# The last batch of a two-softmax cross-attention kernel: first scores of both halves together, and a new order of its output and share work

## The chip, the cores and the metric

The kernel runs on 8 cores of one Trainium2 chip, each with four of the 32 batches. The cores don't exchange anything. The metric is the device time of the slowest core in microseconds (us), the median of several runs.

## The reference

For each batch, `x` is 128 x 320 and the context 128 x 192; the last 4 rows of the context are the `ca` tokens.

```python
query = x @ Wq;  keyt = enc @ Wk;  valt = enc @ Wv          # enc: the first 124 rows of the context
hs = _mha(query, keyt, valt)                                # 8 heads of 40
ca_q1 = einsum('btc,th->bch', ca, Wq_ca)[:, indices, :]     # 128 query rows from the 4 tokens
ca_hs1 = _mha(ca_q1, x, x)
ca_q2 = ca_hs1 @ Wq;  ca_k2 = ca @ Wk_ca;  ca_v2 = ca @ Wv_ca
ca_hs2 = _mha(ca_q2, ca_k2, ca_v2)                          # 4 keys per head
out = (hs + ca_hs2) @ Wout + b_out + x
```

`_mha` is softmax attention with the scale 40 ** -0.5.

## The kernel before

There are three attentions for each batch `b`. **A** is the main one (`hs`), **B** the one over `x` (`ca_hs1`), **C** the small one on B's result (`ca_hs2`), whose scores are called shares. Heads are worked in two halves, `u` = 0 and 1 (the even and the odd heads): half 0 lies in rows 0 to 63 of a 128-row tile and half 1 in rows 64 to 127, four pairs of heads side by side. Numbers are split into high and low parts so that products keep their precision.

Each engine has its own program, written by hand as a list of calls; order is program order on each engine, and semaphores are the only ties. The first three batches share a loop; the last (`b = B - 1` = 3) has lists of its own, in which the remaining work of batch 2 is woven. The steps of that last stage, with the lines at which the trace shows them:

- TensorE: `scores_A` (L636, first scores of A into `s_bank[u]`), `transpose_maxima` (L582), `shifted_scores_B` (L593), `transpose_scores_A` (L645, into `t_bank[u]`, waits for `shifted`), `apply_probs_B` (L606), `transpose_hs` (L674, waits for `hs_made`), `transpose_probs_C` (L625, waits for `p3n_made`), `scores_C` (L614), `apply_probs_A` (L661, waits for `p_split`), `put_out_high`, `put_out_low` and `put_out_C` (L690 to L706): the output product, in parts.
- VectorE: `max_A` (L1047) and `shift_A` (L1080) on the scores; `split_probs_A` (L1086) for the low parts of the probabilities; `sums_A` (L1093) and `normalise_A` (L1098), which make `hs`; `low_hs` (L1105, L1107); the work on shares, `sums_C`, `weigh_shares_C`, `add_shares_C` (L1115, L1119, L1124), `max_C` (L1129), `shift_C` (L1133), `add_probs_C` (L1138), `invert_sums_C` (L1142), `normalise_C` (L1148, makes `p3n`), `low_probs_C` (L1155); `add_residual` (L1161), which makes the output tile `y`.
- ScalarE: `exp_A` (L853 and L856), `exp_C` (L892), and copies at L793: `copy_out_B` (`outT`), `round_hs` (`o_h`), `copy_probs_C` (`p3T`).
- GpSimd: in batch 3 only `split_values` and `add_bias` (L439), the latter for batches 2 and 3 one behind the other.
- SyncE stores `y` batch by batch as `y_added` comes.

The banks of the last two outputs are `s_bank[1]` (batch 2) and `r1` (batch 3), and `transpose_probs_C` of both goes to `s_bank[0]`.

Of the kernel before, what the change touches and what calls it, by code (L numbers as in the profile page):

```python
# [301 lines left out]
def xattn_kernel(nc, x, xT, cT, c_rows, caT, wq, wk, wv, wkca, wvca, wqT, wout, bias, const, out, vw_parts):  # L302
# [3 lines left out]
    with ctx:  # L306
# [160 lines left out]
        def _(pe):  # L467
# [129 lines left out]
            def apply_probs_B(b):  # L597

                pe.wait_ge(s.expB_made, 2 * (b + 1))
                pe.wait_ge(s.x_loaded[b], 16)  # L600
                pe.wait_ge(s.c_filled, b + 1)
                if b == 0:
                    pe.wait_ge(s.g_placed, 3)
                for ch in range(PAIRS):
                    for u in range(2):
                        last = mm(m.b_bank[slot_rows(u), ch * S:(ch + 1) * S], m.x[:, b, 2 * ch + u, :],  # L606
                                  m.pB[:, u, ch, :], start=True, stop=True)
                last.then_inc(s.pvB_made, 1)

            def scores_C(b):  # L610

                pe.wait_ge(s.outT_copied, b + 1)
                for ch in range(PAIRS):
                    last = mm(m.b_bank[:, ch * 2 * SUMS:(ch + 1) * 2 * SUMS], m.outT[:, ch * S:(ch + 1) * S],  # L614
                              m.g[:, b, ch, :, :].rearrange("p j n -> p (j n)"), start=True, stop=True)
                last.then_inc(s.shares_made, 1)

            def transpose_probs_C(b):
                pe.wait_ge(s.p3n_made, b + 1)
                if b < B - 2:  # L620
                    pe.wait_ge(s.hs_made, b + 1)
                else:
                    pe.wait_ge(s.shifted, 2 * B - 1)
                    pe.wait_ge(s.p3T_split, b)
                nc.tensor.transpose(p3T_bank[b][0:NP3, 384:512], m.p3n[:, :], m.ident[:, :]).then_inc(s.p3T_made, 1)  # L625

            def scores_A(b, slots):

                pe.wait_ge(s.qT_copied, b + 1)
                pe.wait_ge(s.k_copied, 2 * (b // 2) + 2)  # L630
                at = (b % 2) * S
                for ch in range(PAIRS):
                    for u in slots:
                        if ch == 0:
                            pe.wait_ge(s.maxB_made, 2 * b + u + 1)
                        last = mm(m.s_bank[u][:, ch * SE:(ch + 1) * SE], m.qT[slot_rows(u), b % 2, ch, :],  # L636
                                  m.kT[slot_rows(u), b // 2, ch, at:at + SE], start=True, stop=True)
                        if ch == PAIRS - 1:
                            last.then_inc(s.sA_made, 1)

            def transpose_scores_A(b, u):
                pe.wait_ge(s.shifted, 2 * b + u + 1)
                pe.wait_ge(s.expB_made, 2 * b + u + 1)
                for ch in range(PAIRS):
                    last = nc.tensor.transpose(m.t_bank[u][0:SE, ch * S:(ch + 1) * S], m.shift[:, u, ch, :],  # L645
                                               m.ident[:, :])
                last.then_inc(s.tA_made, 1)
# [17 lines left out]
            def transpose_hs(b):  # L665
                pe.wait_ge(s.hs_made, b + 1)
                if b < B - 1:
                    wait(pe, s.y_added, b)
                    pe.wait_ge(s.k_copied, min(b + 3, 4))
                else:  # L670
                    pe.wait_ge(s.v_copied, B)
                bank = hsT_bank[b]
                for k in range(NX):
                    last = nc.tensor.transpose(bank[:, k * S:(k + 1) * S], whole_chunk(m.hs[:, :], k), m.ident[:, :])  # L674
                last.then_inc(s.oT_made, 1)

            def put_out_high(b):

                if b == 0:
                    pe.wait_ge(s.wout_zeroed, 1)  # L680
                    pe.wait_ge(s.wout_split, 2)
                pe.wait_ge(s.o_rounded, b + 1)
                if b < B - 2:
                    pe.wait_ge(s.o_split, 2 * (b + 1))
                elif b == B - 2:
                    pe.wait_ge(s.shifted, 2 * B)
                else:
                    pe.wait_ge(s.o_split, 2 * b)
                for k in range(NX - 1):
                    mm(y_bank[b][:, 0:H], m.o_h[:, b % 2, k, :], m.wout_h[:, k, :], start=(k == 0), stop=False)  # L690
                    mm(y_bank[b][:, 0:H], m.o_h[:, b % 2, k, :], m.wout_l[:, k, :], start=False, stop=False)
# [9 lines left out]
            def put_out_C(b):  # L701

                pe.wait_ge(s.p3T_split, b + 1)
                if b == 0:
                    pe.wait_ge(s.vw_placed, 16 * len(V2_PARTS))
                mm(y_bank[b][:, 0:H], m.p3T[:, :], m.vw[:, b, :], start=False, stop=True).then_inc(s.y_made, 1)  # L706
# [58 lines left out]
            scores_B(b)  # L765
            project_values(b)
            apply_probs_A(b - 1, 0)
            scores_A(b, [0])
            transpose_maxima(b)
            apply_probs_A(b - 1, 1)  # L770
            shifted_scores_B(b)
            scores_A(b, [1])
            transpose_scores_A(b, 0)
            apply_probs_B(b)
            transpose_scores_A(b, 1)
            transpose_hs(b - 1)
            transpose_probs_C(b - 1)
            scores_C(b)
            apply_probs_A(b, 0)
            apply_probs_A(b, 1)  # L780
            put_out_high(b - 1)
            transpose_hs(b)
            put_out_low(b - 1)
            put_out_C(b - 1)
            transpose_probs_C(b)
            put_out_high(b)
            put_out_low(b)
# [3 lines left out]
        def _(act):  # L791
# [58 lines left out]
            def exp_A(b, u):  # L850
                act.wait_ge(s.tA_made, 2 * b + u + 1)
                wait(act, s.p_split, 2 * (b - 1) + u + 1)
                nc.scalar.activation(m.pA[0:SE, u, :, :], blocks(m.t_bank[u], SE, PAIRS), ACT.Exp  # L853
                                     ).then_inc(s.expA_made, 1)
                wait(act, s.pvA_made, 2 * (b - 1) + u + 1)
                nc.scalar.activation(m.p_hi[0:SE, u, :, :], blocks(m.t_bank[u], SE, PAIRS), ACT.Exp  # L856
                                     ).then_inc(s.p_hi_made, 1)
# [41 lines left out]
            def round_hs(b):  # L899
                act.wait_ge(s.oT_made, b + 1)  # L900
                copy(m.o_h[:, b % 2, :, :], blocks(hsT_bank[b], 128, NX), s.o_rounded)

            def copy_out_B(b):
                act.wait_ge(s.pvB_made, b + 1)
                wait(act, s.shares_made, b)
                copy(m.outT[:, :], m.b_bank[:, :], s.outT_copied)
# [53 lines left out]
            exp_B(b, 1)  # L960
            exp_C(b - 1)
            exp_A(b, 0)
            copy_out_B(b)
            exp_A(b, 1)
            copy_probs_C(b - 1)
            round_hs(b - 1)
            exp_C(b)
            round_hs(b)
            copy_probs_C(b)
# [2 lines left out]
        def _(dve):  # L972
# [80 lines left out]
            def high_maxima(b):  # L1053

                dve.wait_ge(s.maxB_made, 2 * (b + 1))
                wait(dve, s.maxT_made, b)
                if b == 0:
                    dve.wait_ge(s.max_zeroed, 1)
                v.tensor_copy(m.max_parts[:, :, 0:PAIRS], m.maxB[:, :, :]).then_inc(s.max_hi_made, 1)
# [57 lines left out]
            def weigh_shares_C(b):  # L1117
                dve.wait_ge(s.recB_made, b + 1)
                v.tensor_tensor(m.shares[:, :, :], shares[:, :, 0:HT], over(m.recB[:, :], HT), ALU.mult  # L1119
                                ).then_inc(s.weighted, 1)  # L1120
# [137 lines left out]
            b = B - 1  # L1258
            max_B(b, 1)
            high_maxima(b)  # L1260
            weigh_shares_C(b - 1)
            low_maxima(b)
            add_shares_C(b - 1)
            fill_queries(b)
            max_A(b, 0)
            max_C(b - 1)
            shift_A(b, 0)
            shift_C(b - 1)
            max_A(b, 1)
            sums_A(b - 1)  # L1270
            shift_A(b, 1)
            add_probs_C(b - 1)
            normalise_A(b - 1)
            invert_sums_C(b - 1)
            normalise_C(b - 1)
            split_probs_A(b, 0)
            split_probs_A(b, 1)
            sums_C(b)
            weigh_shares_C(b)
            add_shares_C(b)  # L1280
            sums_A(b)
            max_C(b)
            normalise_A(b)
            shift_C(b)
            low_hs(b - 1)
            add_probs_C(b)
            low_probs_C(b - 1)
            invert_sums_C(b)
            normalise_C(b)
            low_hs(b)  # L1290
            low_probs_C(b)
            add_residual(b - 1)
            add_residual(b)


# [80 lines left out]
```

## Time and profile before

| | us |
|---|---|
| median of 3 runs (74.93 to 75.58) | 74.98 |
| profiled execution, slowest core | 74.45 |
| its span, first to last instruction (core 1) | 72.6 |
| spans of the other cores | 71.3 to 72.4 |
| TensorE busy in the span | 64.2 (88%) |
| VectorE busy | 50.8 (70%) |
| ScalarE busy | 41.2 (57%) |
| GpSimd busy | 26.9 (37%) |
| the chain of work that ended last, share of TensorE, VectorE, DMA | 55%, 21%, 10% |

The span is the time between the first and the last instruction of one core; the profiled execution's time is 1.85 us more. Busy shares are means over the whole span. All times of rows are from the start of the span of core 1, unless a row's heading names another core.

### The profile page before, as it was taken

The page shows a single profiled execution, that of the slowest core. Times are in us where ns is not written, and L with a number is a line of the kernel's source. Part 1 is how long each engine was busy: PE and PEld are TensorE (multiplying, and loading weights), DVE is VectorE, ACT ScalarE, POOL GpSimd, SP SyncE. Part 2 cuts the span into 40 slices and gives each one's busy share as a digit, 9 for nine tenths or more (in the row PEclk, how much of TensorE's full clock was granted, in tenths as well). Part 3 has the DMA queues.
Part 4 walks back from the last instruction along what each step waited for, and adds up shares of the span by engine and source line. Part 5 has one row for each costly group of instructions (what it writes and reads, how often), then busy time and mean ns, then how long its engine had stood idle before and what let it go on. Part 6 is the DMA issues. An engine that isn't in the chain of part 4 may idle for free.

```text
span 72.6 us, 1731 instructions; the slowest of 8 cores (71.3 to 72.6 us)
## 1 busy us (share of the span) xinstructions
PE 64.2 (88%) x620; PEld 53.6 (74%) x620; DVE 50.8 (70%) x142; ACT 41.2 (57%) x97; POOL 26.9 (37%) x47
## 2 busy tenths in 40 slices
PE   4978636999999999899999999999999998996940
PEld 1325216998899998798977998978997996893720
DVE  3063249375769998409999833999957899799950
ACT  5252448535093858997359973439990477823100
POOL 5995000000647210288490476354066466000000
PEclk9999999999999999999999999999999999999996
DMA  0968999999982000005162002000003000000023
GB/s 5 234 143 260 286 240 241 259 288 295 384 320 78 5 0 0 0 0 179 29 170 86 0 0 99 0 0 0 0 0 98 6 0 0 0 9 0 0 74 107
DMA packets 4608, 7.07 MB, mean 97 GB/s; under 512 B 840, under 2 KB 3016, under 8 KB 4600
## 3 DMA queue, kind: packets, MB, share of 16 engines
q1 hardware_dynamic: 4600, 6.96, 33.4%
q8 instruction: 5, 0.08, 0.5%
q14 instruction: 3, 0.02, 0.2%
HBM read 5.98 MB, written 0.98 MB: 96 GB/s over the span
## 4 chain that ended last, share of the span: by engine, by line
PE 55%; DVE 21%; DMA 10%; issue 4%; SPq 3%; ACT 2%; DVEq 0%
DMA wk<-in_wk 10%; PE s_bank L636 6%; PE r L473 5%; PE t_bank L645 4%; PE r L537 4%; DVE maxA L1047 4%; PE a_bank L661 4%; PE b_bank L614 3%; PE r L474 3%; PE b_bank L606 3%; DVE shift L1080 3%; PE a_bank L548 2%; PE s_bank L575 2%; SPq L340 2%; PE r L476 2%
## 5 line engine op out<-in xcount | busy, mean ns | idle before, releaser
L445 POOL TENSOR_TENSOR p_lo<-pA,p_hi 124x512 f16<-124x512 f32 x6 | 7.0, 1165 | 11.6 <-ACT p_hi L856 10.6
L1047 DVE TENSOR_REDUCE maxB<-s_bank 128x4 f32<-128x512 f32 x8 | 5.3, 679 | 2.2 <-PE s_bank L575 2.1
L419 POOL TENSOR_TENSOR x_l<-xT,x_h 128x256 fp32r<-128x256 f32 x3 | 2.2, 732 | 11.8 <-ACT x_h L793 11.6
L1047 DVE TENSOR_REDUCE maxA<-s_bank 128x4 f32<-128x496 f32 x8 | 5.3, 664 | 1.0 <-PE s_bank L636 1.0
L636 PE MATMUL s_bank<-kT,qT 64*128 64x124 f32 x64 | 5.7, 284 | 0.0
L848 ACT ACTIVATE pB<-t_bank 128x512 f32<-128x512 f32 x8 | 4.3, 592 | 2.0 <-PE t_bank L593 2.0
L1080 DVE TENSOR_TENSOR shift<-s_bank,maxA 128x496 f32<-128x496 f32 x8 | 5.4, 670 | 0.0
L645 PE MATMUL t_bank<-ident,shift 128*124 128x128 f32 x32 | 4.9, 276 | 0.3 <-DVE shift L1080 0.3
L636 PEld LDWEIGHTS s_bank<-kT,qT 64*128 64x128 f32 x64 | 4.8, 187 | 0.3 <-issue 0.2
L1025 DVE SCALAR_TENSOR_TENSOR m_st<-r,const 128x512 bf16<-128x512 f32 x4 | 3.0, 751 | 2.9 <-PE r L537 2.8
L853 ACT ACTIVATE pA<-t_bank 124x512 f32<-124x512 f32 x8 | 4.7, 592 | 0.3 <-PE t_bank L645 0.3
L856 ACT ACTIVATE p_hi<-t_bank 124x512 f16<-124x512 f32 x8 | 4.8, 597 | 0.0
L432 POOL TENSOR_TENSOR v_lo<-v_res,v_mid 124x320 bf16<-124x320 f32 x4 | 3.1, 772 | 3.9 <-ACT v_mid L793 3.9
L711 PE MATMUL s_bank<-warm 128*128 128x512 bf16 x8 | 3.6, 631 | 1.0 <-DVE warm L974 1.0
L429 POOL TENSOR_TENSOR v_res<-v_nat,v_hi 124x320 f32<-124x320 f32 x4 | 3.1, 769 | 3.7 <-ACT v_nat L793 3.6
L661 PE MATMUL a_bank<-v_hi,p_hi 124*128 124x41 bf16 x32 | 4.4, 182 | 0.0
L606 PE MATMUL b_bank<-pB,x 128*64 128x128 f32 x64 | 4.4, 278 | 0.0
L661 PE MATMUL a_bank<-v_mid,p_lo 124*128 124x41 bf16 x32 | 4.4, 181 | 0.0
L661 PE MATMUL a_bank<-v_hi,p_lo 124*128 124x41 bf16 x32 | 4.4, 180 | 0.0
L661 PE MATMUL a_bank<-v_lo,p_hi 124*128 124x41 bf16 x32 | 4.4, 180 | 0.0
L661 PE MATMUL a_bank<-v_mid,p_hi 124*128 124x41 bf16 x32 | 4.4, 180 | 0.0
L645 PEld LDWEIGHTS t_bank<-ident,shift 128*124 128x124 f32 x32 | 3.6, 139 | 0.6 <-DVE shift L1080 0.5
(192 smaller groups left out, 214.7 us busy)
## 6 DMA issues: line engine op xcount, KB each, us to landing
x<-in_x SPq DMA_DIRECT2D x4, 256.0 KB, 9.6
xT<-in_xT SPq DMA_DIRECT2D x4, 192.0 KB, 8.3
out<-y SPq DMA_DIRECT2D x4, 160.0 KB, 1.9
wq<-in_wq SPq DMA_DIRECT2D x3, 176.0 KB, 4.3
cT<-in_cT SPq DMA_DIRECT2D x2, 256.0 KB, 7.8
wqT<-in_wqT SPq DMA_DIRECT2D x1, 512.0 KB, 7.2
wout<-in_wout SPq DMA_DIRECT2D x1, 480.0 KB, 9.4
vw<-vw_parts SPq DMA_DIRECT2D x3, 160.0 KB, 3.1
```

What stands on the lines that cost most here:

```text
L445: g.tensor_tensor(m.p_lo[0:SE, u, :, :], m.pA[0:SE, u, :, :], m.p_hi[0:SE, u, :, :], ALU.subtract).then_inc(s.p_split, 1)
L473: mm(dst, act_h(k), w_h[:, k, :], start=(k == 0), stop=False)
L606: last = mm(m.b_bank[slot_rows(u), ch * S:(ch + 1) * S], m.x[:, b, 2 * ch + u, :], m.pB[:, u, ch, :], start=True, stop=True)
L636: last = mm(m.s_bank[u][:, ch * SE:(ch + 1) * SE], m.qT[slot_rows(u), b % 2, ch, :], m.kT[slot_rows(u), b // 2, ch, at:at + SE], start=Tru ...
L645: last = nc.tensor.transpose(m.t_bank[u][0:SE, ch * S:(ch + 1) * S], m.shift[:, u, ch, :], m.ident[:, :])
L661: last = mm(m.a_bank[:, h * (D + 1):(h + 1) * (D + 1)], p[0:SE, u, ch, :], val[0:SE, b % 2, h, :], start=(n == 0), stop=(n == len(pairs) - 1))
L711: mm(m.s_bank[0][:, :], m.warm[:, :], m.warm[:, 0:1].to_broadcast([128, 512]), start=True, stop=True)
L848: nc.scalar.activation(m.pB[:, u, :, :], blocks(m.t_bank[u], S, PAIRS), ACT.Exp).then_inc(s.expB_made, 1)
L853: nc.scalar.activation(m.pA[0:SE, u, :, :], blocks(m.t_bank[u], SE, PAIRS), ACT.Exp).then_inc(s.expA_made, 1)
L856: nc.scalar.activation(m.p_hi[0:SE, u, :, :], blocks(m.t_bank[u], SE, PAIRS), ACT.Exp).then_inc(s.p_hi_made, 1)
L1047: v.tensor_reduce(dst, scores, AX.X, ALU.max).then_inc(sem, 1)
L1080: v.tensor_tensor(m.shift[:, u, :, :], scores_of_A(u), over(m.maxA[:, u, :], SE), ALU.subtract).then_inc(s.shifted, 1)
```

## The change

Only the lists of the last batch change, on three engines. No instruction is added or removed, apart from how repeats are counted. On TensorE the first scores of both halves of batch 3 are issued in one call that alternates between the halves; `transpose_hs(2)` moves ahead of `apply_probs_B(3)`; `put_out_high(2)` moves ahead of `scores_C(3)`, and `put_out_low(2)` and `put_out_C(2)` ahead of `transpose_hs(3)`. On ScalarE `round_hs(2)` moves ahead of `copy_out_B(3)`. On VectorE most of the list is rearranged.

```diff
@@ TensorE
             apply_probs_A(b - 1, 0)
-            scores_A(b, [0])
+            scores_A(b, range(2))
             transpose_maxima(b)
             apply_probs_A(b - 1, 1)
             shifted_scores_B(b)
-            scores_A(b, [1])
             transpose_scores_A(b, 0)
+            transpose_hs(b - 1)
             apply_probs_B(b)
             transpose_scores_A(b, 1)
-            transpose_hs(b - 1)
             transpose_probs_C(b - 1)
+            put_out_high(b - 1)
             scores_C(b)
             apply_probs_A(b, 0)
             apply_probs_A(b, 1)
-            put_out_high(b - 1)
-            transpose_hs(b)
             put_out_low(b - 1)
             put_out_C(b - 1)
+            transpose_hs(b)
             transpose_probs_C(b)
@@ ScalarE
             exp_A(b, 0)
+            round_hs(b - 1)
             copy_out_B(b)
             exp_A(b, 1)
             copy_probs_C(b - 1)
-            round_hs(b - 1)
             exp_C(b)
             round_hs(b)
@@ VectorE
             high_maxima(b)
+            low_maxima(b)
             weigh_shares_C(b - 1)
-            low_maxima(b)
             add_shares_C(b - 1)
             fill_queries(b)
             max_A(b, 0)
             max_C(b - 1)
             shift_A(b, 0)
             shift_C(b - 1)
+            sums_A(b - 1)
             max_A(b, 1)
-            sums_A(b - 1)
+            normalise_A(b - 1)
             shift_A(b, 1)
             add_probs_C(b - 1)
-            normalise_A(b - 1)
             invert_sums_C(b - 1)
+            split_probs_A(b, 0)
             normalise_C(b - 1)
-            split_probs_A(b, 0)
+            low_hs(b - 1)
             split_probs_A(b, 1)
             sums_C(b)
             weigh_shares_C(b)
+            sums_A(b)
+            low_probs_C(b - 1)
+            normalise_A(b)
             add_shares_C(b)
-            sums_A(b)
             max_C(b)
-            normalise_A(b)
             shift_C(b)
-            low_hs(b - 1)
+            low_hs(b)
             add_probs_C(b)
-            low_probs_C(b - 1)
             invert_sums_C(b)
             normalise_C(b)
-            low_hs(b)
+            add_residual(b - 1)
             low_probs_C(b)
-            add_residual(b - 1)
             add_residual(b)
```

TensorE in the middle of batch 3, from the shifted scores of B to the transposed scores of half 1, before (`r1<-ident,hs` is `transpose_hs(2)`, `b_bank<-pB,x` is `apply_probs_B(3)`):

```order
L593 MATMUL t_bank1<-c_full,m_st 128x128 x3
L636 MATMUL s_bank1<-kT,qT 128x124 [waits maxB_made,k_copied,qT_copied]
L636 MATMUL s_bank1<-kT,qT 128x124 x3
L645 MATMUL t_bank0<-ident,shift 124x128 [waits expB_made,shifted]
L606 MATMUL b_bank<-pB,x 64x128 [waits c_filled,x_loaded3,expB_made]
L606 MATMUL b_bank<-pB,x 64x128 x7
L645 MATMUL t_bank1<-ident,shift 124x128 [waits expB_made,shifted]
L674 MATMUL r1<-ident,hs 128x128 [waits k_copied,y_added,hs_made]
```

And now:

```order
L593 MATMUL t_bank1<-c_full,m_st 128x128 x3
L645 MATMUL t_bank0<-ident,shift 124x128 [waits expB_made,shifted]
L674 MATMUL r1<-ident,hs 128x128 [waits k_copied,y_added,hs_made]
L674 MATMUL r1<-ident,hs 128x128 x2
L606 MATMUL b_bank<-pB,x 64x128 [waits c_filled,x_loaded3,expB_made]
L606 MATMUL b_bank<-pB,x 64x128 x7
L645 MATMUL t_bank1<-ident,shift 124x128 [waits expB_made,shifted]
```

The scores of half 1 have left this place (they now alternate with those of half 0 further up), and the transposition of `hs` of batch 2 stands between the transposed scores of half 0 and `apply_probs_B`.

VectorE from the low parts of the probabilities of batch 3 (`p_lo`) to the normalised probabilities of the small softmax (`p3n`), before; `s` and `sh` are tiles of the shares, `hs` is `normalise_A(3)`, the pair `o_l`, `o_h` is `low_hs(2)`:

```order
L1119 TENSOR_TENSOR shares<-b_bank,recB 128x256 [waits recB_made]
L1124 TENSOR_REDUCE s<-shares 128x32 [waits weighted]
L1093 RECIPROCAL recA<-a_bank 128x8 [waits pvA_made]
L1129 TENSOR_REDUCE max<-s 128x8 [waits s3_made]
L1098 TENSOR_TENSOR hs<-a_bank,recA 128x320 [waits oT_made,recA_made]
L1133 TENSOR_TENSOR sh<-s,max 128x32 [waits max3_made]
L1105 TENSOR_TENSOR o_l<-r,o_h 128x256 [waits o_rounded]
L1107 TENSOR_TENSOR o_h<-r,o_h 64x128
L1138 TENSOR_REDUCE sum<-p 128x8 [waits p3_made]
L1155 TENSOR_TENSOR p3T<-s_bank,p3T 32x128 [waits p3T_copied]
L1142 RECIPROCAL rec<-sum 128x8 [waits sum3_made]
L1148 TENSOR_TENSOR p3n<-p,rec 128x96 [waits p3T_made,rec3_made]
```

And now (lines are one lower in the changed file; here the pair `o_l`, `o_h` is `low_hs(3)`):

```order
L1118 TENSOR_TENSOR shares<-b_bank,recB 128x256 [waits recB_made]
L1092 RECIPROCAL recA<-a_bank 128x8 [waits pvA_made]
L1154 TENSOR_TENSOR p3T<-s_bank,p3T 32x128 [waits p3T_copied]
L1097 TENSOR_TENSOR hs<-a_bank,recA 128x320 [waits oT_made,recA_made]
L1123 TENSOR_REDUCE s<-shares 128x32 [waits weighted]
L1128 TENSOR_REDUCE max<-s 128x8 [waits s3_made]
L1132 TENSOR_TENSOR sh<-s,max 128x32 [waits max3_made]
L1104 TENSOR_TENSOR o_l<-r,o_h 128x256 [waits o_rounded]
L1106 TENSOR_TENSOR o_h<-r,o_h 64x128
L1137 TENSOR_REDUCE sum<-p 128x8 [waits p3_made]
L1141 RECIPROCAL rec<-sum 128x8 [waits sum3_made]
L1147 TENSOR_TENSOR p3n<-p,rec 128x96 [waits p3T_made,rec3_made]
```

`sums_A(3)`, `low_probs_C(2)` and `normalise_A(3)` now stand ahead of the sum over shares, and the low parts of `hs` of batch 3 ahead of the sums of the small softmax.

ScalarE around the last roundings, before, and then now; `o_h` is `round_hs`, `outT` is `copy_out_B(3)`, `p<-sh` is `exp_C(3)`:

```order
L856 ACTIVATE p_hi<-t_bank 124x512 [waits pvA_made]
L793 ACTIVATE outT<-b_bank 128x512 [waits shares_made,pvB_made]
L853 ACTIVATE pA<-t_bank 124x512 [waits p_split,tA_made]
L856 ACTIVATE p_hi<-t_bank 124x512 [waits pvA_made]
L793 ACTIVATE p3T<-s_bank 96x128 [waits y_made,p3T_made]
L793 ACTIVATE o_h<-r 128x384 [waits oT_made]
L892 ACTIVATE p<-sh 128x32 [waits sh3_made]
L793 ACTIVATE o_h<-r 128x384 [waits oT_made]
```

```order
L855 ACTIVATE p_hi<-t_bank 124x512 [waits pvA_made]
L792 ACTIVATE o_h<-r 128x384 [waits oT_made]
L792 ACTIVATE outT<-b_bank 128x512 [waits shares_made,pvB_made]
L852 ACTIVATE pA<-t_bank 124x512 [waits p_split,tA_made]
L855 ACTIVATE p_hi<-t_bank 124x512 [waits pvA_made]
L792 ACTIVATE p3T<-s_bank 96x128 [waits y_made,p3T_made]
L891 ACTIVATE p<-sh 128x32 [waits sh3_made]
L792 ACTIVATE o_h<-r 128x384 [waits oT_made]
```

The rounding of batch 2 has moved up; that of batch 3 stays behind the exponential of the small softmax.

## Rows read from the trace of the kernel before

**Rows 1.** The chain in order of time, last stretch: start us, us, what.
```profile
61.73 0.67 PE t_bank L645 x4
...
62.91 0.60 ACT p_hi L856
...
63.53 0.69 DVE p_lo L1086
...
64.84 0.62 DVE s L1124
...
66.88 0.19 DVE sum L1138
...
67.65 0.27 DVE p3n L1148
...
67.97 0.31 PE s_bank L625
...
68.60 0.15 PE r L690
```
**Rows 2.** The chain in batch 2: first scores, both halves.
```profile
46.67 1.09 PE s_bank L636 x16
```
**Rows 3.** Timeline of TensorE, batch 3: start, duration, instruction, idle before and releaser.
```profile
58.76 1.10 PE L636 MATMUL s_bank<-kT,qT 64*128 64x124 f32 x8
59.79 0.65 PE L645 MATMUL t_bank<-ident,shift 128*124 128x128 f32 x4
60.37 1.09 PE L606 MATMUL b_bank<-pB,x 128*64 128x128 f32 x16
...
62.22 0.55 PE L674 MATMUL r<-ident,hs 128*128 128x128 f32 x3
...
62.77 1.00 PE L614 MATMUL b_bank<-g,outT 128*128 128x66 f32 x8
```
**Rows 4.** Timeline of VectorE, batch 3.
```profile
58.11 0.29 DVE L1069 TENSOR_TENSOR c_full<-b_bank,c_st 128x128 bf16<-128x128 f32 x1 [0.23 <-PE b_bank L582]
...
59.61 0.77 DVE L1133 TENSOR_TENSOR sh<-s,max 128x32 f32<-128x32 f32 x1
60.30 0.66 DVE L1047 TENSOR_REDUCE maxA<-s_bank 128x4 f32<-128x496 f32 x1
60.88 0.19 DVE L1093 RECIPROCAL recA<-a_bank 128x8 f32<-128x8 f32 x1
61.00 0.67 DVE L1080 TENSOR_TENSOR shift<-s_bank,maxA 128x496 f32<-128x496 f32 x1
...
61.68 0.48 DVE L1098 TENSOR_TENSOR hs<-a_bank,recA 128x320 f32<-128x320 f32 x1
...
66.01 0.18 DVE L1133 TENSOR_TENSOR sh<-s,max 128x32 f32<-128x32 f32 x1
...
67.94 0.42 DVE L1105 TENSOR_TENSOR o_l<-r,o_h 128x256 fp32r<-128x256 f32 x1
...
68.72 0.28 DVE L1155 TENSOR_TENSOR p3T<-s_bank,p3T 32x128 fp32r<-32x128 f32 x1
```
**Rows 5.** Timeline of GpSimd, batch 3.
```profile
59.46 1.68 POOL L439 TENSOR_TENSOR xb<-x,bias 128x320 f32<-128x320 f32 x2
```
**Rows 6.** Timeline of ScalarE, end of batch 3.
```profile
66.22 0.23 ACT L892 ACTIVATE p<-sh 128x32 f32<-128x32 f32 x1 [2.18 <-DVE sh L1133]
66.73 0.49 ACT L793 ACTIVATE o_h<-r 128x384 fp32r<-128x384 f32 x1 [0.28 <-PE r L674]
```
**Rows 7.** Core 2 by stretches: its length, TensorE busy (instructions), granted clock, DMA.
```profile
4.00:8.00 4.00, 2.56 (x8) 0.99 0.87 223
8.00:12.00 4.00, 2.25 (x7) 0.50 0.98 274
```
**Rows 8.** The chain on core 2 (11.73), and on core 1 (43.50): 256-column matmuls.
```profile
11.73 0.21 PE t_bank L528
...
43.50 0.11 PE r L528
```

## The prediction
> **What bounds the kernel now.** I read three views, in this order. First the chain by engine: TensorE holds 55% of it (the table above), so over the whole run the matmul engine comes close to setting the time. Next the same chain in order of time, from 56.8 us on, since the change touches the last batch alone. There it is another picture [rows 1]: behind the first scores of batch 3 the chain is a ladder between engines, a transposition on TensorE (61.73), an exponential on ScalarE (62.91), the low parts of the probabilities on VectorE (63.53), the sum over shares (64.84), the sums of the small softmax (66.88), its normalised probabilities (67.65), and only from 67.97 on a run of matmuls that goes to the end. From 67.97 everything is fixed work: transposition, eight output matmuls, the product with the shares, one addition, the store. So the question for every moved instruction is one: when does VectorE finish normalise_C(3), now 67.92 (67.65 + 0.27)? Last, the timelines of each engine, for what stands before each step and how far apart starts are; work that follows at once is spaced closer than its duration, so I go by starts where two rows give them.
>
> **Both halves at once.** The first scores of half 1 stood alone: 1.10 us, with the next work 1.03 us behind it, 58.76 to 59.79 [rows 3]; in batch 2 both halves together took 1.09 [rows 2]. So the second half is free when it runs beside the first, and 1.03 us of TensorE work goes. The maximum of half 1 that the merged scores wait for is there at 56.7, as they start. But what stands behind the freed 1.03 us is transpose_scores_A(3, 0), which needs shift_A(3, 0), and VectorE ends that at 59.69: the next instruction there, shift_C, is issued as it ends [rows 4]. So the transposition starts at 59.73 and not at 59.79. Of 1.03 us saved, 0.06 reaches the path; the rest is an idle TensorE.
>
> **VectorE from there.** The new order is shift_C(2), sums_A(2), max_A(3, 1), normalise_A(2). shift_C is issued at 59.61 and takes 0.77, where the same instruction takes 0.18 for batch 3 [rows 4]; it ends as GpSimd's first bias addition, begun at 59.46, ends (two take 1.68) [rows 5]. Neither moves, so VectorE is free at 60.30 as before, though the scores of half 1 have been ready since 57.9. Then 0.12 for sums_A (60.88 to the shift behind it), 0.58 for max_A (60.30 to 60.88), 0.48 for normalise_A [rows 4]: hs(2) is ready at 60.30 + 0.12 + 0.58 + 0.48 = 61.48. shift_A(3, 1) comes behind, and ends near 62.07.
> The Trainium skill, page "SBUF — State Buffer", section "Who interferes with whom", says that a VectorE instruction with both inputs in SBUF is blocked by a GpSimd instruction that reads SBUF, whichever issues second. By it the delay stays; had the long shift_C another cause that the new order removes, everything here would be up to 0.6 us earlier.
>
> **transpose_hs(2) ahead of apply_probs_B(3)** is the costly edit. TensorE works in program order, so apply_probs_B, which could start at 60.37 [rows 3], now stands behind a transposition that waits for hs(2). That starts at 61.53; together with the small transposition it took 0.55 (62.22 to 62.77), so 0.40 alone for three of the four. apply_probs_B starts at 61.93 and not 60.37, takes 1.09, and transpose_scores_A(3, 1) starts at 63.02 and not at 61.73 [rows 1]: **+1.29 us**. shift_A(3, 1) at 62.07 is not what it waits for. On ScalarE round_hs(2) falls in the gap before copy_out_B(3), which waits for apply_probs_B until 63.1 and ends by 63.7, just when the transposed scores are there; so it adds nothing. The exponentials (62.91) and the low parts (63.53) [rows 1] shift by 1.29, and the low parts end at 65.51 and not 64.22.
>
> **VectorE behind the low parts.** Before, add_shares_C(3) started at 64.84 [rows 1], 0.62 after the low parts; the same would now be 66.13. But sums_A(3), low_probs_C(2) and normalise_A(3) stand ahead of it. sums_A(3) waits for apply_probs_A(3, 1). TensorE comes to it at 63.02 + 0.49 (the transposition, by the start behind it) + 0.15 (transpose_probs_C) + 0.60 (put_out_high, now ahead: four matmuls at 0.15, as one of that kind on the chain) [rows 1] + 0.85 (scores_C, its 1.00 us less what the next work overlaps) [rows 3] + 0.50 (half 0 of the probabilities, close to the 0.69 us row of the low parts that runs beside it) = 65.6, so about as the low parts are ready. It ends 0.7 later, 66.3. sums_A starts at 66.34, then 0.12, 0.32 (low_probs_C, as an instruction of its kind) and 0.40: add_shares_C starts at 67.18, **+1.05 us** on top. The instructions behind it are now bare: 0.62, then 0.22 and 0.22 for max_C and shift_C with their hand-overs, 68.24, where the row before is 66.01 + 0.18 = 66.19 [rows 4]. The interleaved pair it no longer carries gives back 0.29. Lateness so far: 2.05.
>
> **low_hs(3) ahead of add_probs_C(3).** ScalarE has exp_C(3) ahead of round_hs(3). The rounding took 0.49 and the exponential 0.23 [rows 6]; it starts near 68.46 though the transposed hs(3) is there at 67.8, and ends at 68.95. VectorE waits 0.7 us for it, then low_hs(3) takes 0.78 (67.94 to 68.72 [rows 4]) and ends at 69.77. Only then the sums, their reciprocals and normalise_C: 67.92 - 66.88 = 1.04 before [rows 1], less 0.32 for the low_probs_C that stood between: 0.72. normalise_C(3) ends at 70.49 and not at 67.92: **+2.57 us** in all, of which this last edit is the remaining 0.5. Before, low_hs(3) ran beside TensorE's last transposition and cost nothing.
>
> Edits at nothing: the earlier low_maxima (what reads it still waits for TensorE) with the work on the shares of batch 2 some 0.2 later, covered by the 0.23 us for which VectorE waits ahead of c_full [rows 4]; add_residual(2) beside transpose_probs_C(3); out(2) stored some 2 us ahead of out(3) instead of 0.8, which can give at most 0.2 us at the very end.
>
> **The clock.** TensorE now stands idle 58.92 to 59.73, 60.4 to 61.5, and from 67.8 to 70.5. On core 2 the granted clock was 0.99 in a stretch where TensorE was busy 2.56 of 4.00 us, and 0.50 in the next [rows 7]; there a 256-column matmul took 0.21 us and at full clock 0.11 [rows 8], so 0.10 more, or 0.125 for 320 columns. The nine of the tail would cost 1.13, with the transposition 1.2, if the clock fell before them; if it falls in their middle, 0.6. The last hole, 2.7 us after a stretch with holes of its own, is larger than any in the trace after 12 us, so I take the middle: +0.6, with 0 and 1.2 as bounds.
> The Trainium skill, "TensorE: Matmul & The Clock Gate", section "A second HAM failure mode: psum-queue depth-cycling", tells of a kernel whose frequent short idle times between groups let the clock swing between its two levels. That speaks for the fall, in the first two holes too.
>
> **Forecast.** Profiled execution 74.45 us (span 72.6 and 1.85 around it), + 2.57 + 0.6 = 77.6. The median of the runs shown is 74.98, 0.53 above: **78.1 us**.
>
> **Rivals.**
> (1) The order costs 2.57 and the clock holds: 77.5; down to 76.9 if shift_C no longer waits. For it: the trace shows no fall after 17 us while work goes on.
> (2) The clock falls already in the first holes, so that apply_probs_B, one transposition of scores and what follows run at the half level: their 1.09 + 0.49 grow by some 0.9, and the tail pays the full 1.2: 74.98 + 2.57 + 0.9 + 1.2 = 79.6; with one of the two, 78.8. For it: two holes of 0.8 and 1.1 us within 2.6 us. Against: between and behind them TensorE is busy.
> (3) VectorE catches up: only the 1.29 of the waiting transposition stays, if the reordered small softmax fits in time that VectorE has anyway: 76.3. Against: from 63.53 on most of the chain is VectorE's [rows 1].
> (4) Faster: TensorE's work is what sets the end, as 55% of the chain suggest, and hs(2) comes early enough that apply_probs_B does not wait. Then the whole 1.03 counts: 73.9. It decides if VectorE issues normalise_A(2) before 60.3. Against: three instructions stand ahead of it in the new order.
> (5) Nothing to measure: the halves don't run side by side in this batch (TensorE +1.1, all inside its idle 0.8 and 1.1 us), and holes and gains cancel within 1%.
>
> **Chances.** Forecast (77.6 to 78.7) 0.45; (1) 0.25; (2) 0.15; (3) 0.07; (4) 0.04; (5) 0.04. About 1% is what a measurement of this kernel tells from no change. Slower by over 1%: 0.92; within: 0.04; faster: 0.04. The range 76.8 to 79.5 holds the forecast, (1), and most of (2).
>
> **What would show it.** Right: the merged scores in 1.1 us; TensorE idle near 59 and again until hs(2) at about 61.5; transpose_scores_A(3, 1) at 63.0; VectorE waiting some 0.7 us before low_hs(3) for round_hs(3); normalise_C(3) ending at 70.5; a granted clock below 1 ahead of the last matmuls on the slowest core. Wrong: apply_probs_B(3) starting before 61, or the sum over shares of batch 3 before 66.

## The result

The changed kernel takes 79.28 us (79.0 to 79.76, 4 runs) against 74.96 (74.55 to 75.58, 4 runs): a ratio of 1.0575, interval 1.0486 to 1.0665, or 4.3 us slower. The forecast was 78.1, range 76.8 to 79.5. The ratios, here and below, leave out executions in which the cores of one die ran slower at a lower granted clock, so they differ a little from the quotient of the medians.

In the profiled execution core 1 has a span of 77.5 us and the other seven 74.7 to 75.5 (before: 72.6 and 71.3 to 72.4). So every core lost some 3 us, and one lost 2 more. The other runs have the same picture with other cores: one to four of them at 76.4 to 77.9, the rest near 75.

The timeline of TensorE on core 1 (start, duration, instruction, idle before with its releaser) shows both; rows of one product of the probabilities each are left out:

```profile
56.68 1.16 PE L636 MATMUL s_bank<-kT,qT 64*128 64x124 f32 x16
...
59.67 0.65 PE L645 MATMUL t_bank<-ident,shift 128*124 128x128 f32 x4 [0.83 <-DVE shift L1079]
61.39 0.90 PE L674 MATMUL r<-ident,hs 128*128 128x128 f32 x3 [1.06 <-DVE hs L1097]
62.22 1.98 PE L606 MATMUL b_bank<-pB,x 128*64 128x128 f32 x16
64.13 0.95 PE L645 MATMUL t_bank<-ident,shift 128*124 128x128 f32 x4
...
71.92 0.45 PE L625 MATMUL s_bank<-ident,p3n 128*96 128x128 f32 x1 [2.57 <-DVE p3n L1147]
```

Both halves of the scores take 1.16 us where one took 1.10 [rows 3]. Behind them are three holes, of 0.83, 1.06 and 2.57 us. `apply_probs_B(3)` starts at 62.22, not at 60.37, and takes 1.98 us instead of 1.09. The same engine by stretches (length, TensorE busy and its instructions, granted clock, DMA) says why:

```profile
58.00:60.00 2.00, 1.17 (x31) 1.00 0.00 0
60.00:62.00 2.00, 0.94 (x6) 0.84 0.00 0
62.00:64.00 2.00, 2.00 (x18) 0.50 0.00 0
64.00:66.00 2.00, 2.00 (x15) 0.80 0.00 0
66.00:68.00 2.00, 2.00 (x49) 1.00 0.03 8
68.00:70.00 2.00, 1.23 (x7) 1.00 0.00 0
70.00:72.00 2.00, 0.08 (x1) 0.90 0.00 0
72.00:74.00 2.00, 2.00 (x8) 0.50 0.23 82
```

The granted clock falls to its half level (1.2 GHz) behind the first two holes, comes back, and falls again ahead of the tail. On core 0, one of the seven that are 2 us faster, it does not fall at the first holes; `apply_probs_B(3)` keeps its 1.09 us there, and only the tail is slow:

```profile
60.00:62.00 2.00, 1.31 (x19) 1.00 0.00 0
62.00:64.00 2.00, 2.00 (x21) 1.00 0.00 0
...
68.00:70.00 2.00, 0.31 (x2) 0.87 0.00 0
70.00:72.00 2.00, 2.00 (x9) 0.50 0.23 82
```

The slow tail is common to all eight cores, whose granted clock is 0.50 in the last stretch with matmuls; the fall in the middle is core 1's alone. What singles it out stays open: core 3 had the same 1.17 and 0.94 us of work from 58 to 60 and from 60 to 62 us, and its granted clock stayed at 1.00.

VectorE of core 1, the steps that answer to [rows 1, 4]:

```profile
59.53 0.75 DVE L1132 TENSOR_TENSOR sh<-s,max 128x32 f32<-128x32 f32 x1
...
60.86 0.47 DVE L1097 TENSOR_TENSOR hs<-a_bank,recA 128x320 f32<-128x320 f32 x1
...
66.24 0.69 DVE L1085 TENSOR_TENSOR p_lo<-pA,p_hi 124x512 f16<-124x512 f32 x1 [2.59 <-ACT p_hi L855]
...
68.66 0.58 DVE L1123 TENSOR_REDUCE s<-shares 128x32 f32<-128x256 f32 x1
...
70.36 0.42 DVE L1104 TENSOR_TENSOR o_l<-r,o_h 128x256 fp32r<-128x256 f32 x1 [0.67 <-ACT o_h L792]
...
71.60 0.26 DVE L1147 TENSOR_TENSOR p3n<-p,rec 128x96 f32<-128x96 f32 x1
```

`hs(2)` is there at 61.33 (61.48 foretold), VectorE waits 0.67 us for the rounding ahead of `low_hs(3)` (0.7 foretold), and the low parts of half 1 start at 66.24 instead of 63.53, of which more than half is the clock (1.5 us, as the experiments show).

### The profile page after: what moved, and what is told of

Its sections match the earlier page's. It is cut to its first block, busy times and chain, and to the rows that moved or that the text cites. A ratio compares the mean times of both kernels' runs of the same rounds, so it can differ in the third digit from the quotient of the medians.

```text
span 77.5 us, 1730 instructions; the slowest of 8 cores (74.7 to 77.5 us)
## 1 busy us (share of the span) xinstructions
PE 66.0 (85%) x620; PEld 55.0 (71%) x620; DVE 51.2 (66%) x142; ACT 41.3 (53%) x97; POOL 26.8 (35%) x47
## 4 chain that ended last, share of the span: by engine, by line
PE 61%; DVE 19%; DMA 8%; issue 4%; SPq 2%; ACT 2%; DVEq 0%
DMA cT<-in_cT 8%; PE s_bank L636 6%; PE b_bank L606 5%; PE a_bank L661 5%; PE r L473 4%; PE b_bank L614 4%; PE t_bank L645 4%; PE r L537 3%; PE r L474 3%; DVE maxA L1046 3%; PE r L674 2%; PE s_bank L575 2%; PE a_bank L548 2%; SPq L340 2%; PE r L476 2%
## 5 line engine op out<-in xcount | busy, mean ns | idle before, releaser
L606 PE MATMUL b_bank<-pB,x 128*64 128x128 f32 x64 | 5.3, 315 | 0.0
L606 PEld LDWEIGHTS b_bank<-pB,x 128*64 128x64 f32 x64 | 4.2, 158 | 0.8 <-issue 0.7
L636 PE MATMUL s_bank<-kT,qT 64*128 64x124 f32 x64 | 4.6, 284 | 0.0
```

## The experiments

The question is how the 4.3 us divide between the order (2.57 in the prediction) and the clock (0.6), and among the edits. Ratios are to the kernel before, with their 95% intervals; 1% is 0.75 us.

| kernel | ratio | interval |
|---|---|---|
| the change | 1.0575 | 1.0486 to 1.0665 |
| hold_first | 1.0455 | 1.0395 to 1.0515 |
| hold_all | 1.0383 | 1.0318 to 1.0447 |
| low_hs_late | 1.0527 | 1.0426 to 1.0628 |
| hs_behind | 1.0424 | 1.0376 to 1.0471 |
| merged_only | 0.9985 | 0.9957 to 1.0013 |
| merged_bias_late | 0.9914 | 0.9895 to 0.9934 |
| hold_low_hs_late | 1.0183 | 1.0153 to 1.0213 |
| reordered | 0.9951 | 0.9925 to 0.9977 |
| hs_early | 1.0348 | 1.0287 to 1.0408 |
| hs_early_hold | 1.0191 | 1.0139 to 1.0242 |
| hold_shares_first | 1.0177 | 1.0116 to 1.0237 |
| bias_late_shares_early | 0.9961 | 0.9925 to 0.9998 |

### The clock: hold_first and hold_all

TensorE gets work for its idle time, matmuls on the zeros of the warm-up into bank `r1`, which nobody reads then and which the next real work overwrites:

```diff
+            def hold(n):
+                for _ in range(n):
+                    mm(m.r1[:, :], m.warm[:, :], m.warm[:, 0:1].to_broadcast([128, 512]), start=True, stop=True)
...
             shifted_scores_B(b)
+            pe.wait_ge(s.y_added, b - 1)
+            hold(3)
             transpose_scores_A(b, 0)
+            hold(4)
             transpose_hs(b - 1)
...
             transpose_hs(b)
+            pe.wait_ge(s.o_split, 2 * b)
+            hold(11)
             transpose_probs_C(b)
```

`hold_first` has the first two, `hold_all` all three. Expected of hold_first:

> The changed kernel with seven idle-time matmuls on TensorE in the two first holes of batch 3 (three ahead of the transposed scores of half 0, four ahead of the transposition of hs(2)), into a bank that nobody reads then; their results are overwritten. In the profiled execution of the changed kernel the granted clock of the slowest core fell at 61.4 us, at the end of these holes, and the transposition, apply_probs_B and the transposed scores took 0.83 + 1.91 + 0.79 us against 0.40 + 1.05 + 0.49 at the full level: 1.6 us. Theory (order plus clock): about 79.3 - 1.6 = 77.7 us, no core with a fall near 61, the fall ahead of the tail still there. Rival (the clock is a bystander, the order alone costs 4.3): 79.3 or a little more, since TensorE has more to do.

Expected of hold_all:

> As hold_first, and eleven more such matmuls in the last hole, between the transposition of hs(3) and that of the last probabilities. Nine matmuls of 320 columns of the tail took 0.27 us each instead of 0.15, with the transposition 1.2 us. Theory (order plus clock): 77.7 - 1.2 = 76.5 to 76.7 us, every core at the full level to the end; that is what the order alone costs, +1.6 to +2.6 over the kernel before at 75.0 (the prediction's sum says 77.5, less what it put too high). Rival: 79.3 or more, the extra matmuls delay the tail.

Measured: 77.52 us and 76.86 us, with 74.36 for the kernel before beside them, so 3.2 and 2.5 us over it. More work on TensorE makes the kernel faster, by 1.2% and then by another 0.7% of the ratio; by the intervals the two together are clear and each alone is not, though every run of hold_all (77.17 at most) is below every one of hold_first (77.19 at least). In `hold_all` the granted clock stays at its full level to the end of the work; its slowest core by stretches:

```profile
60.00:62.00 2.00, 1.80 (x11) 1.00 0.00 0
...
70.00:72.00 2.00, 1.82 (x12) 1.00 0.07 27
```

Its chain in order of time shows the order alone:

```profile
61.52 0.55 PE r L674 x3
62.07 1.03 PE b_bank L606 x16
63.10 0.58 PE t_bank L645 x4
...
70.20 0.27 DVE p3n L1156
...
71.29 0.15 PE r L691
```

The three steps at 61.52, 62.07 and 63.10 were foretold at 61.53, 61.93 and 63.02, and normalise_C(3) ends at 70.47 against 70.49 foretold. The time, 2.5 us over the kernel before by medians and 2.9 by the ratio, agrees with 2.57.

The cores don't reach batch 3 at the same moment, so traces are best compared by the time from the start of its first scores to the end of normalise_C(3), and from there to the end of the span (us):

| | first scores to normalise_C(3) | from there to the end |
|---|---|---|
| before, core 1 (slowest) | 11.16 | 4.7 |
| the change, core 1 (slowest) | 15.18 | 5.6 |
| the change, core 0 | 13.67 | 5.7 |
| hold_all, core 3 (slowest) | 13.66 | 4.4 |

The order costs 2.5 us. The fall behind the first holes costs 1.5 more on the core that has it. The fall ahead of the tail costs about 1.2 on both cores: all eight of the change have 5.2 to 5.7 us there, six of them 5.5 or more, against 4.4 to 4.5 in hold_all. So the clock takes some 2.7 us from the slowest core. Over the runs it is less certain: 2.4 us by medians (79.28 less 76.86), 1.4 by ratios (1.0575 less 1.0383, each known to 0.5 or 0.7 us), since the kernel before took 74.96 us beside the change and 74.36 beside hold_all.

### The tail: low_hs_late and hold_low_hs_late

```diff
             shift_C(b)
-            low_hs(b)
             add_probs_C(b)
             invert_sums_C(b)
             normalise_C(b)
+            low_hs(b)
```

The first is this on the changed kernel; the second has the idle-time matmuls too, six in the last hole.

> The changed kernel with low_hs(3) put back behind normalise_C(3) on VectorE. In the trace of the changed kernel the sums of the small softmax wait from 69.95 to 71.15 for low_hs(3), which waits for the rounding behind the exponential. Theory: normalise_C(3) ends 1.1 us earlier, so 78.2 us, or 77.5 where the shorter hole also saves part of the fall of the clock. Rival (the tail is then held by low_hs(3) itself, which the output product needs): 79.0 to 79.3.

> The changed kernel with low_hs(3) back behind normalise_C(3), as in low_hs_late, and the idle-time matmuls of hold_all (six instead of eleven in the last hole, since it is shorter), so that the clock is the same in both. hold_all was 1.038 of the kernel before. Theory (the sums wait 1.2 us for low_hs(3) on the path): 1.1 us less, 1.023 to 1.025. Rival (in the tail low_hs(3) then comes last and takes most of it back): 1.030 or more.

The first gave 1.0527, only 0.4 us less than the change, with intervals of 0.7 us on either side that don't size the gain (by medians it is 1.2 us, 78.11 against 79.28). In its trace the gain is there: the probabilities end at 70.44 instead of 71.87, 1.3 us earlier counted from the first scores. The slowest core has lost the clock behind the first holes, as in the change, and loses it again while the output product runs, seen in the last output matmuls at 0.27 us each:

```profile
71.11 0.15 PE r L690
71.26 0.22 PE r L691
71.48 0.54 PE r L697 x2
```

With the clock held the same edit gives 1.0183 against 1.0383: 2.0%, 1.5 us, with intervals that allow 0.8 to 2.2, so the 1.1 expected stands (by medians it is 1.0). In hold_low_hs_late the chain no longer passes through the rounding at all:

```profile
68.29 0.24 ACT p L900
68.53 0.02 issue
68.56 0.20 DVE sum L1146
...
69.02 0.27 DVE p3n L1156
...
69.33 0.32 PE s_bank L625
```

normalise_C(3) ends at 69.29, 1.1 us ahead of hold_all when both are counted from the first scores. From there to the end it is 4.7 us instead of 4.4, so the longest core of this trace gains 0.9 us (74.0 against 74.9).

### The waiting transposition: hs_behind, hs_early and hs_early_hold

hs_behind is the changed kernel with that edit undone:

```diff
             transpose_scores_A(b, 0)
-            transpose_hs(b - 1)
             apply_probs_B(b)
+            transpose_hs(b - 1)
             transpose_scores_A(b, 1)
...
             exp_A(b, 0)
-            round_hs(b - 1)
             copy_out_B(b)
+            round_hs(b - 1)
             exp_A(b, 1)
```

> The changed kernel with the transposition of hs(2) behind apply_probs_B(3) instead of ahead of it, and its rounding behind copy_out_B(3). Prediction's step alone (the wait costs 1.29 on the path whatever the clock): 78.0 us. With the clock (the hole of 1.06 us goes, so the slowest core keeps the full level near 61): another 1.2 to 1.6 less, 76.5 to 77. Rival (TensorE's other moved work, put_out_high(2) and the scores of C ahead of the probabilities, is what holds apply_probs_A(3, 1), so the order gives back only 0.2): 79.1 without the clock, 77.5 with it.

It gave 1.0424: 1.1 us less than the change, and 77.28 us. The rival was right on the order. The chain of hs_behind, whose scores are 0.36 us earlier than in the kernel before (its shift_C starts at 59.25, there at 59.61), shows `put_out_high(2)`, `scores_C(3)` and both halves of the probabilities without a gap:

```profile
62.77 0.31 PE s_bank L625
63.08 0.17 PE s_bank L690
...
63.54 0.14 PE s_bank L691
63.69 0.84 PE b_bank L614 x8
64.53 1.02 PE a_bank L661 x40
...
69.48 0.27 DVE p3n L1147
```

The probabilities end at 69.75, 13.35 us behind the first scores, so only 0.3 us ahead of the order alone (13.66); the rest of the 1.1 is that no core fell in the first holes. hold_first, which fills these holes and keeps the order, bears it out: it took 77.52 us, 0.24 more. By the chain, `put_out_high(2)` and the scores of C ahead of the probabilities are what TensorE is late by with the transposition out of the way; no run moved them back.

The same edit by itself, on the kernel before with merged scores and its old tail:

```diff
             transpose_scores_A(b, 0)
+            transpose_hs(b - 1)
             apply_probs_B(b)
             transpose_scores_A(b, 1)
-            transpose_hs(b - 1)
...
             exp_A(b, 0)
+            round_hs(b - 1)
             copy_out_B(b)
...
             shift_C(b - 1)
+            sums_A(b - 1)
             max_A(b, 1)
-            sums_A(b - 1)
+            normalise_A(b - 1)
             shift_A(b, 1)
             add_probs_C(b - 1)
-            normalise_A(b - 1)
```

> merged_only (0.9985 of the kernel before) and the costly edit alone: the transposition of hs(2) ahead of apply_probs_B(3), with what belongs to it, sums_A(2) and normalise_A(2) around max_A(3, 1) on VectorE and the rounding ahead of copy_out_B(3); the tail keeps its old order. Theory: apply_probs_B starts 1.56 us later, the low parts of half 1 1.25 to 1.3 us later, and all of it reaches the end: +1.25 us (1.015 to 1.017) while the clock holds; the clock falls in the two holes on some core, and since the slowest core counts, up to 1.6 us more: 1.02 to 1.038. Rival (the moved work is hidden: what is late in the middle was early before): 1.00 to 1.005.

> hs_early with the seven idle-time matmuls of hold_first in the two holes. Theory: the clock holds and the order alone is left, 1.014 to 1.018. Rival (no part for the clock in this step): the same as hs_early or more.

Measured 1.0348 and 1.0191. With the clock held the edit costs 1.4 us (1.0 to 1.8 by the interval) against 1.29 foretold, all on the path; without, 2.6. In hs_early two of eight cores have the fall; the stretches of core 6 show it after 1.17 and 0.92 us of work in two stretches of 2 us:

```profile
58.00:60.00 2.00, 1.17 (x27) 1.00 0.00 0
60.00:62.00 2.00, 0.92 (x5) 0.70 0.00 0
62.00:64.00 2.00, 2.00 (x17) 0.50 0.00 0
64.00:66.00 2.00, 2.00 (x12) 0.50 0.00 0
```

Those two cores have spans of 75.3 and 75.0, the other six 72.8 to 73.4. The six show the order, the two the order and the clock. The tail does not fall here: the matmuls behind normalise_C(3) run at the full level on all eight cores.

### The merged scores: merged_only

```diff
-            scores_A(b, [0])
+            scores_A(b, range(2))
             transpose_maxima(b)
             apply_probs_A(b - 1, 1)
             shifted_scores_B(b)
-            scores_A(b, [1])
             transpose_scores_A(b, 0)
```

> The kernel before with one edit of the change alone: the first scores of both halves of batch 3 in one alternating call. Theory (the 1.03 us of TensorE go, but the transposed scores behind them wait for shift_A(3, 0) on VectorE, so at most 0.06 us reach the path): no change, 0 to -0.1 us, and an idle TensorE of 0.8 us near 59. Rival (TensorE sets the end): -1.0 us, or -1.4%. Rival (the new hole brings the clock down on some core): +0.3 us or more.

0.9985, within noise of nothing. TensorE's 1.03 us went into a wait for shift_A(3, 0):

```profile
57.48 1.16 PE L636 MATMUL s_bank<-kT,qT 64*128 64x124 f32 x16
...
60.48 0.66 PE L645 MATMUL t_bank<-ident,shift 128*124 128x128 f32 x4 [0.83 <-DVE shift L1079]
61.06 1.09 PE L606 MATMUL b_bank<-pB,x 128*64 128x128 f32 x16
```

This one hole alone brings no fall: `apply_probs_B` behind it takes 1.09 or 1.10 us on all eight cores.

### The sum over shares: hold_shares_first

On hold_low_hs_late, the work on shares in the old places:

```diff
             weigh_shares_C(b)
-            sums_A(b)
-            low_probs_C(b - 1)
-            normalise_A(b)
             add_shares_C(b)
+            sums_A(b)
             max_C(b)
+            normalise_A(b)
             shift_C(b)
+            low_probs_C(b - 1)
             add_probs_C(b)
```

> hold_low_hs_late (1.0183) with the sum over shares of batch 3, its maximum and its shift back ahead of sums_A(3), low_probs_C(2) and normalise_A(3), between them as in the kernel before. The prediction gave this edit 1.05 us of lateness. Prediction's sum: normalise_C(3) 0.6 to 1.0 us earlier, 1.005 to 1.010. Rival (once low_hs(3) is behind the small softmax, hs(3) and its rounding are the last to arrive, so the sum over shares has 0.5 us or more to spare): 0.2 us less at most, 1.015 to 1.018.

1.0177 against 1.0183 would speak for the rival, but the run doesn't decide. VectorE is done with `p3n` at 69.11, and TensorE stands in the idle-time matmuls until 70.30:

```profile
69.00 1.47 PE L711 MATMUL r<-warm 128*128 128x512 bf16 x6
70.30 0.27 PE L625 MATMUL s_bank<-ident,p3n 128*96 128x128 f32 x1
```

So the filler became the path. What the trace does show is that normalise_C(3) is 0.64 us earlier (69.11 against 69.29, with this core 0.47 us behind the other at shift_C), where the prediction gave the edit 1.05 less the 0.29 that the cleared rows behind it give back, 0.76. What that is worth in time is open.

### Versions faster than both: merged_bias_late, reordered, bias_late_shares_early

merged_bias_late is merged_only with this on GpSimd:

```diff
+                if b >= B - 2:
+                    pool.wait_ge(s.p_split, 2 * B)
                 add_bias(b)
```

> merged_only, and GpSimd adds the bias for batches 2 and 3 only when the low parts of the probabilities of batch 3 are done, instead of at 59.46. If shift_C(2) took 0.77 us because GpSimd was reading the same memory, it takes 0.18 now, max_A(3, 1) starts near 59.9 instead of 60.30, the transposed scores of half 1 start behind apply_probs_B at 61.4 instead of 61.7, and the kernel gains 0.3 to 0.5 us (-0.4 to -0.6%). Rival (the long shift_C has another cause): it stays 0.77 and nothing changes.

0.9914, the best of all: 0.65 us faster than before, 0.5 faster than merged_only. shift_C(2) takes its ordinary time, and max_A(3, 1) starts 0.10 us behind it:

```profile
59.49 0.18 DVE L1134 TENSOR_TENSOR sh<-s,max 128x32 f32<-128x32 f32 x1
59.59 0.67 DVE L1048 TENSOR_REDUCE maxA<-s_bank 128x4 f32<-128x496 f32 x1
```

GpSimd's two additions now run at 63.88:

```profile
63.88 1.69 POOL L439 TENSOR_TENSOR xb<-x,bias 128x320 f32<-128x320 f32 x2 [4.62 <-DVE p_lo L1087]
```

From the first scores to the end of normalise_C(3) it is 10.81 us, against 11.15 in merged_only: 0.34 us, as expected. Where the rest of the gain lies was not found.

reordered leaves GpSimd alone and moves the small softmax instead. Its diff on merged_only, VectorE's part (on ScalarE `exp_C(2)` goes behind `copy_out_B(3)`, on TensorE `transpose_probs_C(2)` behind the first half of the probabilities):

```diff
             max_A(b, 0)
-            max_C(b - 1)
             shift_A(b, 0)
-            shift_C(b - 1)
             max_A(b, 1)
-            sums_A(b - 1)
             shift_A(b, 1)
-            add_probs_C(b - 1)
+            max_C(b - 1)
+            shift_C(b - 1)
+            sums_A(b - 1)
             normalise_A(b - 1)
+            split_probs_A(b, 0)
+            add_probs_C(b - 1)
             invert_sums_C(b - 1)
             normalise_C(b - 1)
-            split_probs_A(b, 0)
             split_probs_A(b, 1)
```

> A version from what the traces show: the kernel before with both halves of the first scores at once, and on VectorE max_A and shift_A of half 1 directly behind those of half 0, the small softmax of batch 2 after them (its exponential behind copy_out_B(3) on ScalarE), on TensorE scores_C(3) and half 0 of the probabilities ahead of the transposed probabilities of batch 2. Nothing is put ahead of apply_probs_B(3). Theory: shift_A(3, 1) ends at 61.0 instead of 61.7, the low parts at 63.8 instead of 64.2, the end 0.4 us earlier: ratio 0.995. Rival (the later small softmax of batch 2 holds something else): 1.00 to 1.01.

0.9951, as expected. Here too shift_C(2) takes 0.19 us: it starts as GpSimd's additions end, which may be part of the gain. The last one is merged_bias_late with `scores_C(3)` ahead of `transpose_hs(2)`, and `sums_C(3)` ahead of the low parts of half 1:

```diff
             transpose_scores_A(b, 1)
+            scores_C(b)
             transpose_hs(b - 1)
             transpose_probs_C(b - 1)
-            scores_C(b)
...
+            sums_C(b)
             split_probs_A(b, 1)
-            sums_C(b)
```

> merged_bias_late (0.9914) with scores_C(3) ahead of the transposition of hs(2) on TensorE and sums_C(3) ahead of the low parts of half 1 on VectorE. Theory: scores_C(3) waits only for copy_out_B(3) and can fill TensorE's time, and the reciprocal of the sums leaves the path: 0.1 us, 0.990. Rival (scores_C(3) now waits for copy_out_B(3) with the transposition of hs(2) queued behind it): 0.992 to 0.998.

0.9961: no gain over merged_bias_late, rather a loss, so the theory falls; the intervals of the two just overlap. Whether the queued transposition of `hs(2)` is the reason was not tried. Its trace shows one new thing, shift_C(3) at 0.34 us instead of 0.18, now beside GpSimd's late additions.

## Why the prediction was right, and where it was not

**Both halves at once.** Right: 1.16 us for both, 1.03 us freed and turned into a wait for shift_A(3, 0) (0.83 us with its hand-over); alone it changes nothing measurable (0.9985).

**VectorE to hs(2).** Right in each time, to 0.15 us. The cause of the long shift_C was taken to be GpSimd's addition; merged_bias_late shows it, 0.76 us falls to 0.18 when the addition goes elsewhere. The Trainium skill, page "SBUF — State Buffer", section "Who interferes with whom", has this rule (two inputs in SBUF against a GpSimd instruction that reads SBUF), and the traces agree with it: 0.75 us beside an addition, 0.18 without one. With the merged scores it is worth 0.65 us to this kernel; by the traces 0.34 of that is on the path to normalise_C(3).

**The waiting transposition.** +1.29 us was foretold; alone, with the clock held, it is 1.4 us (1.0191 less 1.0), and in the trace of hold_all the transposed scores of half 1 start at 63.10 against 63.02. But the step is not what undoing it gives back: in the new order 0.3 us, since by the chain of hs_behind `put_out_high(2)` and the scores of C, which stand ahead of the probabilities, take its place. The prediction added steps along one chain, each on top of the last, and did not say what the next one would be if one of them went.

**VectorE behind the low parts.** The sum of the lateness was right, 2.57 foretold and 2.5 us in the trace of hold_all and 2.5 to 2.9 in time. So was its division along the chain: counted from the first scores, shift_C(3) starts 2.04 us later in hold_all than before (2.05 foretold), and normalise_C(3) adds 0.46 (0.5). What the 0.5 is not is the price of low_hs(3), which the prediction called it. Between these two points the old order had low_hs(2) and low_probs_C(2), which other edits moved away; the 0.5 is what low_hs(3) costs less what they gave back. Undone alone, with the clock held, low_hs(3) gives back 1.1 us in the trace and 1.0 to 1.5 in time.

**The clock** is the term that was mis-sized. The forecast took 0.6 us, for a fall in the middle of the tail alone, and nothing for the first holes. On the slowest core the fall in the tail cost about 1.2 us, as six of eight cores had it ahead of the whole tail, and the fall behind the first two holes another 1.5; over the runs the clock is worth 1.4 us by ratios and 2.4 by medians. That is rival (2), put at 79.6 with a chance of 0.15; the time was 79.28. Its price for the first holes, 0.9, was low too. So the forecast is 1.2 us short, by the clock and not by the order, and the time lies in the range because the range reached into this rival. What decided was that eight cores run the same holes and the slowest counts: one to four cores of eight reached 76.4 us or more in each of the four runs, and the one of them that has a trace is the one with the fall in the middle. The forecast weighed the fall as if one core ran. The Trainium skill, "TensorE: Matmul & The Clock Gate", section "A second HAM failure mode: psum-queue depth-cycling", tells of short idle times between groups that make the clock swing between its two levels; the trace of core 1 agrees, with a granted clock of 1.00, 0.50, 1.00 and 0.50 around holes of 0.83, 1.06 and 2.57 us.

**The rivals.** (1), the clock holds: excluded by the stretches. (3), VectorE catches up: excluded by hold_all, still 1.038. (4), faster: the merged scores alone gave nothing, so the 1.03 us that they free are not on the path. (5): the halves do run side by side.

## What to carry to other kernels

Work in an in-order queue that waits for a late result must not stand ahead of work that is ready: the transposition put ahead of `apply_probs_B` cost its whole wait, and the hole cost nearly as much again in the clock (1.4 us and 1.2). A hole in TensorE's work has two prices, the wait and the fall of the clock behind it; with eight cores take the price of the core that falls. Before counting what an edit on a chain costs, ask what comes next if it is undone, and look for short instructions of VectorE that are several times their usual length beside GpSimd: moving GpSimd's addition was the largest gain here (0.9914, merged scores included).

## What the runs showed of the hardware

- TensorE finished sooner with more to do: eighteen matmuls on zeros in its idle time took the kernel from 1.0575 to 1.0383. Zeros were enough to hold the granted clock at its full level through these holes.
- The fall in the middle is a matter of single cores. In the change one of eight had it, and another with the same work in the same stretches did not. In hs_early two of eight had it behind the same two holes (0.83 and 1.08 us), with spans 1.6 to 2.5 us over the others'. One hole of 0.83 us alone brought none (merged_only).
- At the half level all of TensorE's steps stretch, not only long matmuls: the transposition 0.90 us instead of 0.55, `apply_probs_B` 1.98 instead of 1.09, the transposed scores 0.95 instead of 0.65.
- A VectorE instruction of 128 x 32 took 0.75 to 0.77 us beside GpSimd's addition on every core of the kernel before and of the change, and 0.18 on every core of merged_bias_late, without it.
